# QKV stage: the next group is turned between the second and third chunk, other orders on ACT and DVE, first rows and weights loaded through two queues, and stirring matmuls ahead

## The diff under test

Six things change, all in `qkv_phase`.

- PE: `queries_keys` is called twice, for chunks 0 and 1 and for chunks 2 and 3, and `turn` of the next group stands between them instead of behind all four.
- ACT: its step is now chunks 0 and 1, the gates of the group before, the high half of the next, chunks 2 and 3, the normalisation two ahead. Before it was the four chunks, high, normalise, gates.
- DVE: low parts 0 and 1, statistics and variance of the group two ahead, gates, low, shift, low parts 2 and 3, values. Before, the gates stood ahead of statistics, and low parts 2 and 3 between statistics and variance.
- SP: the load of the first rows stands ahead of the biases; the two loads of weights are issued by ACT.
- In the head, DVE makes the first shift before the low half of the weights.
- PE: 32 stirring matmuls at the stage's start, 4 behind the first turn; the wait for the weights stands behind these.

```diff
--- before.py
+++ after.py
@@ -136,7 +136,8 @@
 
 
 CHOOSE_LINKS, ENTER_LINKS = 12, 4
-STIR_FIRST, STIR, STIR_FFN = 12, 8, 32
+STIR_FIRST, STIR, STIR_FFN, STIR_TURN = 12, 8, 32, 4
+STIR_QKV = 32
 X_BUFS, XN_BUFS, W_BUFS, ROOT_BUFS = 4, 2, 3, 4
 
 
@@ -1265,9 +1266,7 @@
     with nc.Block() as block:
         @block.sync
         def _(sp):
-            sp.dma_start(w32[:, :, 0:3 * D], weights["wqkv"].rearrange("(k p) n -> p k n", p=P)).then_inc(w_in, 16)
-            sp.dma_start(w32[:, :, 3 * D:NG], weights["wg"].rearrange("(k p) n -> p k n", p=P),
-                         allow_slow_non_contiguous=True).then_inc(w_in, 16)
+            sp.dma_start(x[0][:, :, :], group(scratch["acc1"], 0)).then_inc(x_in[0], 16)
             sp.dma_start(bias_qk[:, :], weights["bqkv"][0:2 * D].rearrange("(c p) -> p c", p=P),
                          allow_slow_non_contiguous=True).then_inc(w_in, 16)
             sp.dma_start(bias_v[:, :], weights["bqkv"][2 * D:3 * D].partition_broadcast(P)).then_inc(w_in, 16)
@@ -1299,7 +1298,7 @@
                 sp.dma_start(group(scratch["gate"], 2 * i + b), gate[b][:, :, :]).then_inc(gate_out[b], 16)
 
             def step(i, s):
-                if group_exists(i, s + 3):
+                if group_exists(i, s + 3) and s != -3:
                     load(i, s + 3)
                 if group_exists(i, s):
                     store(i, s)
@@ -1360,6 +1359,9 @@
 
         @block.scalar
         def _(act):
+            act.dma_start(w32[:, :, 0:3 * D], weights["wqkv"].rearrange("(k p) n -> p k n", p=P)).then_inc(w_in, 16)
+            act.dma_start(w32[:, :, 3 * D:NG], weights["wg"].rearrange("(k p) n -> p k n", p=P),
+                          allow_slow_non_contiguous=True).then_inc(w_in, 16)
             act.wait_ge(w_in, 80)
             for lo, hi, scale in W_COLUMNS:
                 ins = act.activation(w[:, 0, :, lo:hi], w32[:, :, lo:hi], ACT.Copy, scale=scale)
@@ -1381,10 +1383,11 @@
                     ins = act.activation(xT[b][0][:, k, :], psT[k][:, :], ACT.Copy)
                 ins.then_inc(xT_hi[b], 1)
 
-            def queries_keys(i, s):
+            def queries_keys(i, s, chunks):
                 i, b = group_turn(i, s)
-                act.wait_ge(qk_out[b], 64 * i)
-                for n in range(4):
+                if 0 in chunks:
+                    act.wait_ge(qk_out[b], 64 * i)
+                for n in chunks:
                     act.wait_ge(qk_sum[n % 2], 4 * i + 2 * b + n // 2 + 1)
                     act.activation(qk[b][:, n, 0, :], psQ[n % 2][:, :], ACT.Identity,
                                    bias=bias_qk[:, n:n + 1]).then_inc(qk_hi[n % 2], 1)
@@ -1398,20 +1401,26 @@
                 ins.then_inc(exp_ready[b], 1)
 
             def step(i, s):
-                if group_exists(i, s):
-                    queries_keys(i, s)
                 if group_exists(i, s + 1):
-                    high(i, s + 1)
-                if group_exists(i, s + 2):
-                    normalise(i, s + 2)
+                    queries_keys(i, s + 1, (0, 1))
                 if group_exists(i, s):
                     gates(i, s)
-            group_steps(act, 2, step)
+                if group_exists(i, s + 2):
+                    high(i, s + 2)
+                if group_exists(i, s + 1):
+                    queries_keys(i, s + 1, (2, 3))
+                if group_exists(i, s + 3):
+                    normalise(i, s + 3)
+            group_steps(act, 3, step)
 
         @block.tensor
         def _(pe):
-            pe.wait_ge(w_lo, 1)
             terms = ((0, 0), (0, 1), (1, 0))
+
+            def stir(times):
+
+                for _ in range(times):
+                    pe.matmul(psQ[0][:, :], c["w1"][:, 0, 0, 0:P], c["w1"][:, 0, 0, 0:GTOK], start=True, stop=True)
 
             def turn(i, s):
                 i, b = group_turn(i, s)
@@ -1423,10 +1432,11 @@
                                            c["ident"][:, :])
                 ins.then_inc(turned[b], 1)
 
-            def queries_keys(i, s):
+            def queries_keys(i, s, chunks):
                 i, b = group_turn(i, s)
-                pe.wait_ge(xT_lo[b], i + 1)
-                for n in range(4):
+                if 0 in chunks:
+                    pe.wait_ge(xT_lo[b], i + 1)
+                for n in chunks:
                     pe.wait_ge(qk_lo[n % 2], 4 * i + 2 * b + n // 2)
                     for k in range(KD):
                         for wh, xh in terms:
@@ -1449,11 +1459,17 @@
 
             def step(i, s):
                 if group_exists(i, s):
-                    queries_keys(i, s)
+                    queries_keys(i, s, (0, 1))
                 if group_exists(i, s + 1):
                     turn(i, s + 1)
+                if s == -1:
+                    stir(STIR_TURN)
+                    pe.wait_ge(w_lo, 1)
+                if group_exists(i, s):
+                    queries_keys(i, s, (2, 3))
                 if group_exists(i, s):
                     values(i, s)
+            stir(STIR_QKV)
             group_steps(pe, 1, step)
 
         @block.vector
@@ -1530,20 +1546,19 @@
             def step(i, s):
                 if group_exists(i, s + 1):
                     queries_keys(i, s + 1, (0, 1))
+                if group_exists(i, s + 3):
+                    statistics(i, s + 3)
+                    variance(i, s + 3)
                 if group_exists(i, s):
                     gates(i, s)
+                if group_exists(i, s + 2):
+                    low(i, s + 2)
                 if group_exists(i, s + 3):
-                    statistics(i, s + 3)
+                    shifts(i, s + 3)
+                if s == -3:
+                    weights_low()
                 if group_exists(i, s + 1):
                     queries_keys(i, s + 1, (2, 3))
-                if group_exists(i, s + 3):
-                    variance(i, s + 3)
-                if group_exists(i, s + 2):
-                    low(i, s + 2)
-                if s == -3:
-                    weights_low()
-                if group_exists(i, s + 3):
-                    shifts(i, s + 3)
                 if group_exists(i, s + 1):
                     values(i, s + 1)
             group_steps(dve, 3, step)
```

## What the kernel has to compute

```python
x = _layernorm(x)                                   # over the 256 features
qkv = x @ Wqkv + bqkv                               # 256 -> 768
q, k, v = jnp.split(qkv, 3, axis=-1)                # 16 heads of 16
gate = sigmoid(x @ Wg + bg)                         # one number a token
out = (1 - gate) * local_attention(q, k, v) + gate * attention_to_first_64(q, k, v)
```

## Where the time went without the edit

| | |
|---|---|
| median of 3 runs | 2987.75 us (2983.49 to 2991.12) |
| profiled execution | 2981.7 us, of it span 2979.9 us |
| busy over the span | PE 88%, POOL 58%, DVE 56%, ACT 53% |
| QKV stage | 977.3 us, first DMA issue, to 1174.3 us, first instruction of attention |
| in it | head to the first chunk of group 0, 20.3 us; then 16 groups to 1162.3; then the last values' way out |

### One profiled run, no edit

One profiled execution on the slowest core, in us unless ns is written; L12 is line 12 of the kernel. 1 busy time (PEld: TensorE's weight loads), 2 busy tenths in 40 slices (PEclk: granted clock), 3 DMA queues, 4 the chain that ended last, 5 costly groups with the idle time before them and its releaser, 6 DMA issues. The chain is left out here.

```text
span 2979.9 us, 87647 instructions
## 1 busy us (share of the span) xinstructions
PE 2621.1 (88%) x27348; PEld 2231.9 (75%) x27349; DVE 1660.9 (56%) x4620; ACT 1566.4 (53%) x3494; POOL 1721.9 (58%) x1932
## 2 busy tenths in 40 slices
PE   5659999999998585788888888879859999999997
PEld 4539999989998353677777777746638998999997
DVE  7853333333332585899999999948833333333332
ACT  4424444444443463798998998933314444444443
POOL 6754444444444353688888888837744444444444
PEclk7569999999999798999999999989969999999999
DMA  8512333333333487344444444335413333333332
GB/s 263 185 62 47 50 47 49 49 48 50 49 47 52 127 215 162 90 97 92 98 91 111 91 98 98 80 117 178 158 24 52 48 50 48 48 50 48 49 49 46
DMA packets 430349, 254.38 MB, mean 85 GB/s; under 512 B 251671, under 2 KB 407960, under 8 KB 429978
## 3 DMA queue, kind: packets, MB, share of 16 engines
q1 hardware_dynamic: 364760, 179.57, 24.0%
q0 software_dynamic: 60800, 72.93, 14.8%
q10 hardware_dynamic: 4674, 0.54, 0.1%
HBM read 162.30 MB, written 98.97 MB: 88 GB/s over the span
## 5 line engine op out<-in xcount | busy, mean ns | idle before, releaser
L1174 DVE SCALAR_TENSOR_TENSOR ffn_hT<-ffn_psH,ffn_hT 128x512 f16<-128x512 f32 x544 | 376.1, 692 | 1011.2 <-ACT ffn_hT L1136 1011.2
L1070 PE MATMUL ffn_psH<-ffn_xT,const_w 128*128 128x256 f16 x6528 | 736.1, 273 | 0.0
L1084 PE MATMUL ffn_psY<-const_w,ffn_hT 128*128 x6528 | 734.9, 273 | 0.0
L1070 PEld LDWEIGHTS ffn_psH<-ffn_xT,const_w 128*128 x6528 | 639.2, 98 | 75.7 <-issue 1.3
L1084 PEld LDWEIGHTS ffn_psY<-const_w,ffn_hT 128*128 128x128 f16 x6528 | 638.7, 98 | 72.4
L1136 ACT ACTIVATE ffn_hT<-ffn_psH 128x512 f16<-128x512 f32 x544 | 324.6, 597 | 232.0 <-PE ffn_psH L1070 231.7
L1147 ACT ACTIVATE ffn_y<-ffn_psY,ffn_entry 128x256 f32<-128x256 f32 x272 | 114.2, 471 | 626.3 <-PE ffn_psY L1084 619.9
L1897 ACT ACTIVATE att_prob<-att_psS,att_shift 128x192 f32<-128x192 f32 x1024 | 347.8, 423 | 79.4 <-DVE att_probG L1961 77.9
L1683 POOL TENSOR_TENSOR att_probT<-att_prob,att_probT 128x512 f16<-128x512 f32 x320 | 370.8, 1159 | 25.6
L1017 POOL DMA_INDIRECT scratch_acc<-ffn_y,ffn_entry x136 | 218.9, 1609 | 171.8 <-ACT ffn_y L1147 148.5
L1017 POOL DMA_INDIRECT out<-ffn_y,ffn_entry x136 | 217.9, 1603 | 169.0 <-ACT ffn_y L1147 147.3
(11 more groups left out here) (193 smaller groups left out, 4279.4 us busy)
## 6 DMA issues: line engine op xcount, KB each, us to landing
att_k<-scratch_ks SPq DMA_DIRECT2D x192, 96.0 KB
route_w<-in_L_ffn_W SPq DMA_DIRECT2D x16, 1024.0 KB, 7.1
att_v<-scratch_vs SPq DMA_DIRECT2D x32, 408.0 KB, 3.4
scratch_vs<-qkv_vrow SPq DMA_DIRECT2D x16, 544.0 KB, 4.2
att_v<-scratch_vs SPq DMA_DIRECT2D x32, 272.0 KB, 3.8
att_v<-scratch_vs SPq DMA_DIRECT2D x64, 136.0 KB, 3.6
route_x<-in_L_attn_hidden_states SPq DMA_DIRECT2D x16, 512.0 KB, 8.3
scratch_acc<-in_L_attn_hidden_states SPq DMA_DIRECT2D x16, 512.0 KB
```

Of the source, the lines that this page charges most:

```text
L1070: ins = pe.matmul(psH[f2][:, f * SLOTS:(f + 1) * SLOTS], w1[:, wh, k * FFN + col:k * FFN + col + P], xT[b][xh][:, k, :], start=(k == 0 and ...
L1084: ins = pe.matmul(psY[b][:, h * D:(h + 1) * D], hT[b][hh][:, f, h * P:(h + 1) * P], w2[:, wh, f * D:(f + 1) * D], start=(f == 0 and (wh, h ...
L1174: dve.scalar_tensor_tensor(hT[b][1][:, 2 * f2:2 * f2 + 2, :].rearrange("p f n -> p (f n)"), psH[f2][:, :], 0.0, hT[b][0][:, 2 * f2:2 * f2 ...
```

## A guess before measuring

PE was taken to lead, with DVE and DMA close behind and ACT late before chunk 2. Terms -4.6 - 2.7 - 4.6 - 1.4 - 1.0 = -14.3 us put the median at 2973.5 us, range 2965 to 2987.

## Measured

New time over old: 0.9979, so close to no change.

The kernel after takes 2979.83 us, the median of 11 runs (2974.4 to 2981.91), against 2985.93 us for the kernel before in as many (2981.04 to 2991.12). The ratio is 0.9979 [0.9971, 0.9988]: 6 us won, where 14 were forecast. That is inside the 0.3% called no change ahead of the runs, though the interval leaves 1 out. The profiled execution took 2979.79 us, of it span 2978.0. The span is only 1.9 us shorter than before's, because a phase that the change does not touch, the second router, took 212.3 us here and 208.5 in the profile of before; over all profiles here it lies between 207.2 and 214.9. So the stage is compared by its own windows, and the whole by the medians.

The account below looks back on a forecast made before the run.

Parts of the forecast that it names:

- the five terms: QKV stage: before group 0 -4.6, group 0 -2.7, 13 periods -4.6, group 14 to 15 -1.4, last group -1.0 us.
- the head alone: Rival: loop stays at 10.26 us, clock not held until group 0 starts; -6 us, 2982; chance 0.1.
- The x load: Loop: load issued behind the stores lands late for statistics, setting a 9.95 us period over two periods; 13 periods -4.6 us.
- The rival with the held-back load: Loop: gate store holds the x load back, landing 6.8 to 7.1, period 10.8 to 11.1; 2984 to 2988; chance 0.2.
- DVE's order as the next limit, 9.4,: Loop: DVE's sequence alone limits the period to 9.4 us; as a rival -21 us, 2967, chance 0.18.
- PE's part: Loop: turn fits in the wait before chunk 2, PE's bound 8.8 us; group 14 to 15 -1.4 us.
- The last group and the tail: Last group: no turn, chunk 2 starts at S+3.03 instead of S+4.06; -1.0 us.
- The head: Before group 0: x issued first lands sooner, PE starts at 993.0 instead of 997.61; -4.6 us.
- The clock: Group 0: stirring holds the clock at 1.00, so 9.1 instead of 11.78 us, -2.7; a drop before 993.0 costs +3.6.

Follow-up runs that it names:

- The wide pieces alone: Changed kernel with the gate's store in 128 pieces of 32 bytes instead of 512 of 8, output wrong: 2951.33 us, 0.9898 of before.
- the wide pieces in the old order, the layout alone: Kernel before with the gate stored in 32-byte pieces and attention's load reading that layout in four DMAs instead of two: 2980.67 us, 0.9993 of before.
- more stirring: Changed kernel with 44 stirring matmuls at the stage's start instead of 32, and 8 behind the first turn instead of 4: 2979.29 us, 0.9975 of before.
- the order alone: Changed kernel with the head of the kernel before (old load order, no stirring, low weights ahead of the shift): 2981.42 us, 0.9997 of before.

## Afterwards

### Why the prediction was right or wrong

The range 2965 to 2987 held the time, 2979.83. The forecast was 6 us below it, and faster by over 0.3%, which had the larger chance, did not come; the result lies in the band called no change. Of the five terms two missed. The range held partly by luck: the load's loop was the costly one that the prediction had as a rival, with 2984 to 2988, and it cost less than that because the gates, priced at 1.08 us in it, took 0.50, which is some 6 us over the 12 periods. The nearest number was that of the head alone, 2982, which had a chance of 0.1.

- **The x load, the step that failed.** It is this sentence: "I take the landing as tied to the values store and not to the load's own issue". From it L, the landing, was to shrink to 6.1 us and the period to be 9.95. Measured, the gap between the issues of the values store and the load grew to 3.1 us (1028.66 to 1031.80) instead of 2.2, and L stayed at 6.9, so that the load landed 10.1 us after the values store's issue and not 8.3. Between the two issues stands the gate's store. The wide pieces alone took L to 4.5 and the period to 8.78. The reason given, that data flow at 0.80 share, read the share as bytes: with the wide pieces in the old order it is 0.63 for the same bytes, so about a fifth of it went with the form of the gate's store. The Trainium skill (DMA: Bandwidth & Descriptors, Queues, rings and completion order), on which the prediction leaned, has each engine consume its descriptors in ring order. The landings of the period above come in the order of the issues: gate 1036.3 (5.1 us after its issue), load 1038.8. But the order does not explain the delay, since the values store ahead of the gate's is held up too (7.1 us for 3.1). The error was to take the gate's store for 4 KB. Why 8-byte pieces slow the packets near them stays open.
- **The rival with the held-back load** had the mechanism and a chance of 0.2. Its landing of 6.8 to 7.1 was right; its period of 10.8 to 11.1 was too long by 0.4 to 0.7, because the 4.0 from statistics to issue contained gates at 1.08 us. In their old place the three run while POOL subtracts (L1523 takes 0.55 us in the earlier trace rows); in their new place that is over and they take 0.50 (1030.40 to 1030.90). POOL's subtraction is not the whole reason: with the gates first in the new order it runs too, and L1539 takes 0.17. So the loop is 3.5 + 6.9, not 4.0 + 6.9, and the whole 13 periods gave +0.5 us, where the rival comes to +6 to +9 (10 to 14 back on the -4.6).
- **DVE's order as the next limit, 9.4,** was never reached. It carries the same 1.08 for 0.50 and comes to 8.8 without it; PE's own 8.8 bounds the loop: with the load out of the way the period is 8.78. The first period of the kernel after, whose load still lands in time, took 8.87 and not 9.4.
- **PE's part** was right: the idle before chunk 2 is gone, the wait is now ahead of chunk 0, and from group 14 to 15, with no load to wait for, 8.69 us was measured against 8.8. The last group and the tail gave 0.7 of 1.0.
- **The head** was right within 0.2 us in the profile of the kernel after, and that was favourable: x landed 6.2 us after the first issue (976.75 to 982.99), against 5.9 to 6.0 worked out, and S of group 0 came at 15.57 where 15.7 was meant. In the other profiles with the new head x landed after 6.5 to 6.9 us and S came at 16.0 to 16.8.
- **The clock, the second miss.** The gap between the stirring matmuls and the turn was put at 2.8 us and was 3.42, since the 32 took 8.44 us and not 9.32. The length of the gap alone does not account for the miss, for the clock fell behind gaps of 2.4 to 2.95 us in five other profiles. The row that should carry it showed 1.00 in one gap of 2 us. The clock fell behind the turn, and group 0 gave 0.9 of 2.7 us. Head and group 0 were put at 15.7 + 9.1 = 24.8 us with the clock held; where it held they took 24.7 (more stirring) and 24.9. This sum came out by parts that offset each other, a head of 16.0 to 16.2 and a group 0 of 8.7. The price of the fall was overstated: some 0.5 to 1.7 us, not 3.6.

What the prediction did not have in view was the second limit at nearly the height of the first. The rival that asked for this, "what the reorder frees on PE, the load takes back", described the loop's outcome (10.26 to 10.30) though it was put with the head and only given 0.1.

### What to carry to other kernels

Before a loop is sped up by its order, work out every loop that closes through a DMA's issue (who frees the buffer, who issues, what stands ahead in the queue, when it is called for) and price the stores near it by their pieces as well as by bytes. A high share of the DMA engines at few GB/s in short windows is a sign; here it came one to three microseconds behind the pieces, so look at what passed just before. A change that measures as nothing can be one half of a gain: here the order alone was 0.9997 and the layout alone 0.9993 of before, and both with the new head 0.9902. When an early load and a shorter store cure the same wait, one is enough, and the time tells nothing of the second.

### What the runs showed of the hardware that I had not expected

- A store of 512 pieces of 8 bytes made the landing of the load behind it 2.4 us longer (6.9 against 4.5 with 128 pieces of 32 bytes) and that of the values store ahead of it 4.0 (7.1 against 3.1). The microsecond in which the pieces passed had a share of 0.37; the slow packets, 0.15 us each against 0.044, came behind them. At the stage's end the tail is 2.7 us longer with the 8-byte pieces (21.0 and 18.3).
- A queue at a share of 102.1% carried the loop without a single wait, with landings of 8.4 us; a queue at 71.3% held it back 1.6 us a period. The time of the load's issue decided there, not how full the queue was.
- DVE's first operation of the gate, on 128x4 values, took 0.55 us beside POOL's subtraction in the old order and 0.17 behind it in the new one; but with the gates first it took 0.17 beside the subtraction too. The cause is open.
- Behind 32 stirring matmuls and a gap of 2.4 to 3.5 us the clock fell in six of seven profiles and held in one, behind the longest gap of all, 3.54 us. With 44 it held in the three kernels that had them. What makes the difference between the one and the six is open; eight transposes and four matmuls behind the gap did not keep it up.
